# Input in three spans and query rows by identity products in an eight-core attention and expert kernel

## The edit

x comes in three spans (slot 0, slot 1, slots 2 and 3), each with its keys, and the steps of projection and splitting are placed by the plan. The query rows of slot 0 are no longer copied by DMA: products with rearranged identity matrices (`picks`) put them in PSUM and ScalarE copies them to `qs`. The rows of slot 1 are copied by SyncE's queue, those of slots 2 and 3 by SyncE's and GpSimd's. Small constants come as bf16 from ScalarE's queue. The fillers ahead of the projection are 26 in place of 40, and the 26 between projection and ring are gone. ScalarE in place of VectorE copies the turned maxima. GpSimd takes, of VectorE's steps, the low parts and key sums of the later spans and, for three slots, two steps at the end of attention (L922 and L927). The turn of a chain comes six ring units after its last unit, before it was four. The first two weight pieces are fetched at one point, and nine gate and up jobs in place of eight are done in two parts beside attention.

```diff
-AHEAD = 8
+AHEAD = 9
...
-BEFORE, BETWEEN, AMONG = 40, 26, 1
+BEFORE, AMONG = 26, 1
 FILLED = 24
-SPANS = 2
-KSPAN, QSPAN = T // SPANS, NTOK // SPANS
+SPAN_SLOTS = ((0,), (1,), (2, 3))
+SPANS = len(SPAN_SLOTS)
...
+OFF_VECTOR = {(7, "DVE"): 0.75, (8, "DVE"): 0.75}
...
-                sp.dma_start(xt[:, 0], xT[:, 0]).then_inc(x_loaded[0], 16)
-                sp.dma_start(xt[:, 1], xT[:, 1]).then_inc(x_loaded[1], 16)
-
                 for i in range(SPANS):
-                    for a in range(HA):
-                        sp.wait_ge(q_hi, i * HA + a + 1)
-                        for row in range(HIGH):
-                            copy_row(sp, i, a, row)
+                    cols = slice(KC * KAT[i], KC * KAT[i + 1])
+                    sp.dma_start(xt[:, cols], xT[:, cols]).then_inc(x_loaded[i], 16)
+                sp.dma_start(ident[:], ident_d).then_inc(ident_loaded, 16)
+
+                for a in range(HA):
+                    for row, part in enumerate(Q_PART):
+                        sp.wait_ge((q_hi, q_mid, q_lo)[part], HA + a + 1)
+                        copy_row(sp, 1, a, row)
...
                 maxima_rows(0)
+                high_copies(0)
                 maxima_rows(1)
-                sp.wait_ge(m_loaded[1], 16)
+                high_copies(1)
+                maxima_rows(2)
...
+                def pick(i, a, half):
+
+                    pe.wait_ge(picks_made, 1)
+                    if a == 1:
+                        pe.wait_ge(q_rest, half + 1)
+                    bank = pick_ps[i][a][half]
+                    for part, ready in enumerate((q_hi, q_mid, q_lo)):
+                        pe.wait_ge(ready, i * HA + a + 1)
+                        for h in range(HPICK):
+                            lhs = picks[:, part, half * HPICK + h].rearrange("p r d -> p (r d)")
+                            last = nc.tensor.matmul(bank[0:SROWS, h * P:(h + 1) * P], lhs, qp[i][a][:, part],
+                                                    start=(part == 0 and h == 0), stop=(part == PARTS - 1 and h == HPICK - 1))
+                    last.then_inc(q_picked, 1)
 
...
+                    if span_of(j) < PICKED:
+                        pe.wait_ge(rows_picked, 2 * (j * HA + a) + rows_half(unit) + 1)
...
                 keep_busy(misc, BEFORE)
                 pe.wait_ge(wqkv_loaded, 16)
-                for i in range(SPANS):
-                    project(i)
-                keep_busy(ring[0], BETWEEN)
...
+                nc.scalar.dma_start(identb[:].bitcast(F32), identb_d).then_inc(identb_loaded, 16)
                 nc.scalar.dma_start(pack[:], pack_d).then_inc(wqkv_loaded, 16)
+                nc.scalar.dma_start(signs[:].bitcast(F32), signs_d).then_inc(masks_loaded, 16)
+                nc.scalar.dma_start(ks[SROWS:MROWS, :].bitcast(F32), krow_d).then_inc(rows_loaded, 16)
+                nc.scalar.dma_start(qs[SROWS:XROWS, :, :].bitcast(F32),
+                                    qrow_d.unsqueeze(1).to_broadcast([CROWS, H, NTOK // 2])).then_inc(rows_loaded, 16)
...
+                def query_rows(i, a, half):
+                    heads = slice(a * HH + half * HPICK, a * HH + (half + 1) * HPICK)
+                    act.wait_ge(q_picked, 2 * (i * HA + a) + half + 1)
+                    nc.scalar.copy(qs[0:SROWS, heads, QAT[i]:QAT[i + 1]],
+                                   pick_ps[i][a][half][0:SROWS].rearrange("p (h t) -> p h t", h=HPICK)).then_inc(rows_picked, 1)
...
+                def turned(r):
+                    _, n, _ = RING[r]
+                    act.wait_ge(ring_ready, r + 1)
+                    nc.scalar.copy(mrow[:, n, :], ring[r % RB][0:PARTS * HH, 0:P]).then_inc(turn_copied, 1)
...
+                    if i:
+                        nc.scalar.activation(km[:, cols], krest[:, cols], ACT.Copy, scale=kab[:, 1:2]).then_inc(km_ready, 1)
...
+                by_head = identb[:].rearrange("p (d h) -> p h d", h=HH).unsqueeze(2)
+                for part in range(PARTS):
+                    rows = Q_PART.count(part)
+                    r0 = Q_PART.index(part)
+                    last = nc.vector.tensor_copy(picks[:, part, :, r0:r0 + rows], by_head.to_broadcast([P, HH, rows, HD]))
+                last.then_inc(picks_made, 1)
...
-                pool.wait_ge(x_loaded[0], 16)
-                pool.dma_start(qs[SROWS:XROWS, :, :], qrow_d.unsqueeze(1).to_broadcast([CROWS, H, NTOK])).then_inc(rows_loaded, 16)
-                pool.dma_start(ks[SROWS:MROWS, :], krow_d).then_inc(rows_loaded, 16)
-                pool.dma_start(identb[:], ident_d).then_inc(masks_loaded, 16)
-                pool.dma_start(signs[:], signs_d).then_inc(masks_loaded, 16)
-                pool.dma_start(ident[:], ident_d).then_inc(ident_loaded, 16)
-                for i in range(SPANS):
-                    for a in range(HA):
-                        for row in range(HIGH, len(Q_PART)):
-                            pool.wait_ge((q_hi, q_mid, q_lo)[Q_PART[row]], i * HA + a + 1)
-                            copy_row(pool, i, a, row)
...
                     if n == 2:
+                        for a in range(HA):
+                            for row in range(HIGH, len(Q_PART)):
+                                pool.wait_ge((q_mid, q_lo)[Q_PART[row] - 1], (SPANS - 1) * HA + a + 1)
+                                copy_row(pool, SPANS - 1, a, row)
                         pool.wait_ge(m_loaded[1], 16)
                         fetch(pool, 0)
+                        fetch(pool, 1)
...
+                def low_part(i, a):
+                    pool.wait_ge(q_mid, i * HA + a + 1)
+                    pool.wait_ge(q_rest, i * HA + a + 1)
+                    nc.gpsimd.tensor_tensor(qp[i][a][:, 2], qrest[i][a][:], qp[i][a][:, 1], ALU.subtract).then_inc(q_lo, 1)
...
+                def key_parts(i):
+                    cols = slice(KAT[i], KAT[i + 1])
+                    pool.wait_ge(km_ready, i + 1)
+                    pool.wait_ge(krest_ready, i + 1)
+                    nc.gpsimd.tensor_tensor(ks[0:SROWS, cols], krest[:, cols], km[:, cols], ALU.add).then_inc(ks_ready, 1)
...
+                    if step == 7:
+                        pool.wait_ge(rstd_ready, nth(j))
+                        nc.gpsimd.tensor_scalar(x1[:, o], buf(z, j)[:], mv[:, o, 0:1], rstd[:, o:o + 1], ALU.subtract,
+                                                ALU.mult).then_inc(x1_ready, 1)
+                    if step == 8:
+                        pool.wait_ge(hi_ready, nth(j))
+                        pool.wait_ge(x1T_ready, nth(j))
+                        nc.gpsimd.tensor_tensor(xr[1][:, :, at(j)], x1T[:, :, at(j)], xr[0][:, :, at(j)].bitcast(F32),
+                                                ALU.subtract).then_inc(lo_ready, 1)
```

More of the change, by code:

```diff
@@ L155, with span_of, rows_half @@
 JOB_OF = {i: n for n, (i, _, _) in enumerate(JOBS)}
+OFF_VECTOR = {(7, "DVE"): 0.75, (8, "DVE"): 0.75}
+def span_of(j):
+    return [j in slots for slots in SPAN_SLOTS].index(True)
+def rows_half(unit):
+    return int(max(h for h, _, _, _ in unit) >= HPICK)
 def attention_plan():
     wake = {"PE": 0.43, "ACT": 0.22, "DVE": 0.28, "POOL": 0.3}
[L163 to L166, removed]
+    fetch, to_strips, to_full = 6.0, 0.14, 0.19
+    carried = {("score", "turned"): 3.5, ("ring", "lo", 1): 5.0, ("ring", "lo", 2): 9.0, ("vturn", "vt"): 3.5, ("first cut", "turned"): 9.0, ("cut", "POOL"): fetch}
+    arrive = {("q", 1, 0): 0.5, ("q", 2, 0): 2.7, ("ring", 0): 4.0}
     finish = [(0, "PE", 0.43), (0, "DVE", 0.18), (1, "DVE", 0.4), (2, "PE", 0.22), (2, "ACT", 0.27), (3, "PE", 0.86),
@@ new lines, in attention_plan @@
+    free_bank = {(0, 1, 0): ("rest", 0, 0), (0, 1, 1): ("rest", 0, 1)}
+    for i in range(PICKED):
+        for a in range(HA):
+            for half in range(2):
+                add("pick", ("pick", i, a, half), "PE", 0.7, ("lo", i, a), *[free_bank[t] for t in [(i, a, half)] if t in free_bank])
+                add("rows", ("rows", i, a, half), "ACT", 0.6, ("pick", i, a, half))
+    add("vturn", ("vturn", 0), "PE", 0.06, ("vt", SPANS - 1), ("rest", 2, 0))
+    add("vs", ("vs", 0), "DVE", 0.2, ("vturn", 0))
@@ L178, in attention_plan @@
     for r, (kind, n, unit) in enumerate(RING):
         masks = 0 if kind == "turn" else sum(k0 + keys == (2 * CHAINS[n][0] + 2) * P for _, k0, keys, _ in unit)
-        needs = [("max", r - RB)] * (r >= RB) + [("split", n)] * (kind == "turn")
+        needs = [("max" if RING[r - RB][0] == "unit" else "turned", r - RB)] * (r >= RB) + [("split", n)] * (kind == "turn")
+        if kind == "unit":
+            j, a = CHAINS[n]
+            i = span_of(j)
+            needs += [("ks", i), ("rows", i, a, rows_half(unit)) if i < PICKED else ("lo", i, a)] + [("krest", 0), ("vt", 0)] * (r == RB - 1)
@@ L181, in attention_plan @@
         add("ring", ("ring", r), "PE", 0.22 + 0.06 * masks + 0.11 * AMONG * (RB <= r < FILLED), *needs)
```

(88 more changed lines are left out.)

225 lines of the change are left out of this document (141 added, 84 removed).

## The program it belongs to

```python
q = (x @ Wq).reshape(B, T, 16, 16).transpose(0, 2, 1, 3)
k, v = x @ Wk, x @ Wv                      # one head of 16
w = softmax(mask(einsum("bhqd,bkd->bhqk", q, k) * 0.25))
x = layernorm(x + merge(einsum("bhqk,bkd->bhqd", w, v)) @ Wo)
p = softmax(x @ gate.T); val, idx = top_k(p, 8)
# the last 4 experts of a token may be swapped for a similar one of its first 4
for e in range(32):
    g, u = split(x @ Wgu[e].T)
    y += (silu(g) * u) @ Wd[e].T * combine[:, e]
out = layernorm(x + y)
```

## The kernel as it stood

| what | us |
|---|---|
| time, median of 3 runs | 233.49 (233.36 to 233.85) |
| time of the profiled execution | 233.04 |
| its span on the slowest core (core 1) | 231.4 |
| TensorE busy in the span | 210.7 (91%) |
| VectorE busy | 154.2 (67%) |
| ScalarE busy | 102.5 (44%) |
| GpSimd busy | 84.9 (37%) |
| maxima, VectorE, 80 reductions | 50.9 |

### One profiled run, no edit

How to read it: one execution, slowest core, us unless ns; L and a number is a source line. 1 busy time by engine, 2 the same in 40 slices (tenths; PEclk the granted TensorE clock), 3 DMA queues, 4 the chain that set the end, 5 groups by cost and what they waited for, 6 DMA issues and landing times.

```text
span 231.4 us, 5866 instructions; the slowest of 8 cores (228.6 to 231.4 us)
## 1 busy us (share of the span) xinstructions
PE 210.7 (91%) x1728; PEld 157.3 (68%) x1728; DVE 154.2 (67%) x310; ACT 102.5 (44%) x199; POOL 84.9 (37%) x106
## 2 busy tenths in 40 slices
PE   6998996799998999999999989899999999999970
PEld 4765453365653455758989867678778888999960
DVE  0168987378999968311566971998755457988854
ACT  2162051657867667686224534233333224654400
POOL 0556225534758651000000637927042422345111
PEclk9999999589999999999999999999999999999995
DMA  5499356512252215430000252043100002200002
GB/s 139 131 143 147 36 153 168 136 42 71 69 134 78 69 16 93 114 94 3 3 3 0 48 159 68 11 129 76 61 3 0 3 0 72 58 13 0 0 3 92
DMA packets 8550, 15.26 MB, mean 66 GB/s; under 512 B 2253, under 2 KB 5453, under 8 KB 8520
## 3 DMA queue, kind: packets, MB, share of 16 engines
q1 hardware_dynamic: 6376, 8.44, 15.1%
q0 software_dynamic: 2000, 6.05, 12.4%
q10 hardware_dynamic: 144, 0.38, 0.7%
HBM read 13.53 MB, written 0.52 MB: 61 GB/s over the span
## 4 chain that ended last, share of the span: by engine, by line
PE 76%; DVE 8%; issue 7%; DMA 3%; POOL 2%; ACT 2%; DVEq 0%; POOLq 0%; ACTq 0%; SPq 0%
PE ring L661 21%; PE scored L661 17%; PE ring L542 8%; PE scored L567 6%; PE pv L591 6%; PE misc L517 4%; POOL prod L1168 2%; DMA stage<-in_guT 2%; PE ring L546 1%; PE misc L692 1%; PE misc L630 1%; PE pv L692 1%; DVE x L922 1%; DMA qs<-mrow 1%; PE misc L621 1%
## 5 line engine op out<-in xcount | busy, mean ns | idle before, releaser
L661 PE MATMUL scored<-xr,wg 128*128 128x512 f32 (+1 forms) x264 | 52.8, 349 | 3.6 <-DVE ga L1030 3.5
L886 DVE TENSOR_REDUCE mx<-ring 128x1 f32<-128x512 f32 (+1 forms) x80 | 50.9, 681 | 6.5 <-PE ring L542 4.9
L767 ACT ACTIVATE pr<-scored 128x512 f32<-128x512 f32 x72 | 38.8, 603 | 26.4 <-PE scored L569 11.9
L661 PEld LDWEIGHTS scored<-xr,wg 128*128 128x128 f32 x264 | 41.1, 188 | 11.0 <-issue 5.5
L661 PE MATMUL ring<-wd,hr 128*128 128x256 f32 x288 | 39.5, 295 | 0.0
L1153 POOL TENSOR_TENSOR wg<-stage,wg 128x768 fp32r<-128x768 f32 x16 | 29.2, 1832 | 24.5 <-ACT wg L821 24.5
L661 PEld LDWEIGHTS ring<-wd,hr 128*128 128x128 f32 x288 | 37.3, 190 | 0.8 <-issue 0.2
L542 PE MATMUL ring<-ks,qs 104*128 104x512 bf16 (+1 forms) x96 | 31.2, 354 | 2.8 <-DVE ks L873 1.0
L813 ACT CAST hr<-hf 128x512 fp32r<-128x512 f32 x24 | 14.8, 619 | 30.7 <-DVE hf L1044 23.5
L807 ACT ACTIVATE th<-scored 128x512 f32<-128x512 f32 (+1 forms) x29 | 14.6, 503 | 29.5 <-PE scored L661 24.1
L1030 DVE SCALAR_TENSOR_TENSOR ga<-th,scored 128x512 f32<-128x512 f32 (+1 forms) x29 | 16.3, 561 | 13.5 <-ACT th L807 13.4
(11 more groups left out here) (168 smaller groups left out, 247.7 us busy)
## 6 DMA issues: line engine op xcount, KB each, us to landing
stage<-in_guT POOLq DMA_DIRECT2D x8, 384.0 KB, 3.8
stage<-in_guT SPq DMA_DIRECT2D x8, 384.0 KB, 3.6
stage<-in_dT SPq DMA_DIRECT2D x5, 384.0 KB, 3.3
stage<-in_dT POOLq DMA_DIRECT2D x3, 384.0 KB, 3.9
xt<-in_xT SPq DMA_DIRECT2D x2, 512.0 KB, 7.3
qs<-qp SPq DMA_DIRECT2D x12, 64.0 KB, 5.5
qs<-qp POOLq DMA_DIRECT2D x12, 64.0 KB, 5.6
sel<-in_sel POOLq DMA_DIRECT2D x1, 576.0 KB, 6.2
```

The costliest lines, as they stand in the source:

```text
L661: last = nc.tensor.matmul(dst, lhs(a, c), rhs(b, c), start=(first and i == 0), stop=(stop and i == len(pairs) - 1))
L767: nc.scalar.activation(pr[x % NPR][:], scored[x % RB][:], ACT.Exp, scale=SCALE).then_inc(exp_done, 1)
L886: nc.vector.tensor_reduce(dst, bank[:, 0:len(unit) * keys].rearrange("p (n k) -> p n k", k=keys), AX.X, ALU.max).then_inc(ring_free, 1)
```

## Expected

The prediction took the maxima to pace the first 109 us. Its terms, 4 + 4.5 + 2.2 + 1 = 11.7 us at most, were counted at 60%, 7 us: 233.5 - 7 = 226.5 us, range 221 to 232.5.

## Timing with the edit

The edit cost 1.9% of the run time.

The change makes the kernel slower: the ratio to the kernel before is 1.0187, 95% interval 1.0167 to 1.0208, so 4.4 us on 233.5 us; the runs compared took 237.41, 238.28 and 238.33 us. In the other three runs of the changed kernel two or four cores had a mean clock of only 0.90 to 0.91; in the profiled one (246.07 us) cores 2, 3, 6 and 7 were granted 0.81 from 155 to 157 us on, until about 237 to 241 us, so what follows is read from cores 0, 1, 4 and 5, with spans of 231.7 to 234.9 us, and for 2, 3, 6 and 7 only up to the last product with the values.

What follows compares the result with a forecast made beforehand.

Steps and rivals of the forecast that it cites:

- one more job in narrow parts: Beside attention: one more expert job done in narrow parts, listed among the reasons part of the 11.7 us is lost; no own size.
- is TensorE's and stays: The experts' stretch behind attention: bound by TensorE, so its length was to stay unchanged.
- 7 us off the path up to the end of attention: Attention and the first expert jobs, first 109 us: 60% of at most 11.7 us was counted as gained, 7 us.
- The first product of the ring, 5 to 7 us earlier, 4 us of it to survive: Start of attention: a quarter of x, narrower splits, no row copy for slot 0; 5 to 7 us earlier, about 4 kept.
- The wait for the first weight piece, 4.5 us back: ScalarE at the first weight cut: TensorE has little to do for some 4.5 us; later cut, most of it back.
- The granted clock, 2.2 us back: TensorE in the 8 us behind that hole: clock 0.73 costs 2.2 us of work; without the hole it stays full.
- The step of 1.84 us off VectorE, 1 us: VectorE during attention: a step of 1.84 us leaves this engine, worth about 1 us.
- pace attention: First 109 us: the maxima pace the work, with VectorE waiting for keys and query rows before any score.
- The strongest way to the other side, near 236 us: GpSimd, behind its cuts, delivers late; engines wait in fixed order, clock falls in new gaps; near 236 us; slower: 0.11.

## Looking back

### Why the prediction was wrong

The forecast was 226.5 us (221 to 232.5), faster; measured was a loss of 4.4 us. The main cause of the loss is one that the forecast weighed only as "one more job in narrow parts": the change does nine of the experts' gate and up jobs in two parts in place of eight, and both the places of TensorE's routing products and those of VectorE's routing steps are counted from that number. With this constant alone put back the changed kernel took 233.58 us (0.9989 of before, 0.9953 to 1.0025); with it alone changed, the kernel before took 239.09 us (1.0228).

Two steps failed. The forecast said that the experts' stretch "is TensorE's and stays"; it grew from about 122 to 125 us on each of the four cores that were not at 0.81 there. And it counted 7 us off the path up to the end of attention; attention ended 0.4 us earlier in the mean, and with the constant put back, when the loss was gone, nothing of the 7 us was left in the time either.

- **How the constant costs.** VectorE's order has one full-width job less ahead of the first routing sum, so it stands there 8.16 us in place of 5.46, TensorE waits 3.67 us in one piece for a bank, and its clock then falls to half for 3.4 us, within the next twelve products. Also, the second routing product came 34.6 us behind attention's last product in place of 31.3, with one job of 2.8 us less left to cover the 22 us of the routing's chain. With VectorE's steps one job later the long wait went and 235.3 to 236.9 us were left; with the two products back at the places that eight jobs gave them, nine jobs kept, the cores without a stretch at 0.81 took 122 us again. That last result is read from four cores of one trace, and the kernel's time on that chip, 235.07 us and more, neither confirms nor denies it.
- **The first product of the ring, 5 to 7 us earlier, 4 us of it to survive.** It came 3.5 us earlier in the mean, 15.5 for 19.0 us. (The 20.50 us that the forecast started from is a later product on the chain; on that core the first one stood at 18.6.) Its place said little: the last projection product of the queries moved from 13.7 to 23.0 us, behind the first ring products, the 48 identity products took 3.6 us of TensorE on core 0, almost half of it at the lower clock, and the first product with the values came 5.3 us later.
- **The wait for the first weight piece, 4.5 us back.** That wait went, and GpSimd's queue of six copies and two fetches (4.5 us) ahead of one split took its place: TensorE stood still 2.8 us near 36 us. The term was also too large: the 4.5 us are a piece of the chain of waits, and TensorE itself had stood still for 2.3 to 3.3 us there. Between 30 and 50 us its time without work was 3.5 us before and 3.4 us after. With the split moved ahead of the copies and fetches, the wait for the piece came back (6.07 us on the chain).
- **The granted clock, 2.2 us back.** Behind the hole the clock fell again, to 0.50 for 3.2 to 3.4 us on every core, a loss of 1.7 us, where the kernel before had lost 1.7 us on three cores and 3.4 us on five. But a new fall came at the start (0.50 from 8.9 to 15.6 us on core 0), since TensorE had no work between its last filler and the weights, which landed at 10.0 us there. Together the clock cost 4.3 us up to the last values' product, in the mean of the cores, against 2.8 us before. The Trainium skill, "TensorE: Matmul & The Clock Gate", section "What's actually happening", says that the gate gives 1.2 GHz to an idle array and 2.4 GHz to a busy one. The traces agree: in the kernel before with the constant alone changed, six products of 512 columns took 2.90 us behind the wait, at 0.50, and 1.56 us at 1.00. With all 40 fillers the start kept 1.00 on seven of eight cores, but the runs took 238.0 to 238.3 us, no better.
- **The step of 1.84 us off VectorE, 1 us.** Only one of its four instances had that length; the others took 0.41 us, and on GpSimd each took 1.22 us. The long one ran beside a subtraction of GpSimd of 1.80 us (from 69.47 us) and ended just behind it. The Trainium skill, "SBUF — State Buffer", section "SBUF: two separate sides", says that VectorE in some modes and GpSimd take turns at one port pair, each for a whole instruction; this row fits it. VectorE's load fell from 42.3 to 37.6 us between 48 and 108 us on core 0 and moved nothing, as TensorE was busy for 57.5 of these 60 us before and 58.9 after. So the maxima did not pace attention from 48 us on, as the forecast had it.

Where the 4.4 us lie can be read from the spans. In the three runs compared a core took 2.9 us longer in the mean (233.36 us against 230.49 in twelve runs of the kernel before), close to the 3.1 us of the longer stretch less the 0.4 us of attention. The slowest core, which sets the time, stood 2.7 us above the mean of its run in place of 1.6, and the time beyond the slowest span grew by 0.3 us. Why the cores drift further apart is open. The traces with the same wait of 3.67 us show two things that could do it, as they did not hit all cores alike: 0, 1.7 or 3.4 us of lost clock behind the wait, and, with nine jobs in the kernel before or with 40 fillers, some 6 to 16 us at 0.81 between 160 and 178 us.

The strongest way to the other side, near 236 us, had the right kind of mechanism, fixed orders and clock falls in new gaps, but at another place and by another engine; that its time lies near the measured one is in part luck.

### What to carry to other kernels

When a constant of the schedule changes, look for all that is counted from it: steps of a side chain that are pinned to "n jobs in" slide together with it, and against what they wait for. In a fixed order, read each engine's place in it, not its load: an engine idle for 8 us was harmless by itself, and cost time through the one instruction behind its wait. And an earlier first product is no gain until the work that moved behind it has been added up. Nor is a piece of the chain of waits the time that the busiest engine would win: 4.5 us of chain stood over 2.3 to 3.3 us in which TensorE was without work.

### What the runs showed of the hardware

The same wait of TensorE cost very different amounts of clock. Behind 3.67 us without work near 146 us the clock fell to 0.50, and what that cost was 1.7 us on all eight cores of the changed kernel; 3.4 us on six cores and 1.7 on two in the kernel before with nine split jobs; 3.4 us on three cores, 1.7 on four and nothing on one with 40 fillers. A wait of 1.2 us a little earlier cost none on any core. One of 1.4 us cost 1.7 us on two cores of eight, in the run with VectorE's routing steps one job later.

Beside the two levels there is 0.81, and it comes to several cores at the same time. In the run of the kernel before with nine split jobs all cores fell to it near 161 us, some 13 us behind the wait, cores 0 to 3 until about 170 us and cores 4 to 7 until about 176. But the long wait is not needed for it: with eight split jobs and GpSimd's split moved ahead, on another chip, cores 0 to 3 were at 0.81 from 158 us for 13 to 15 us, and none had waited longer than 1.2 us behind attention. In the profiled run of the changed kernel cores 2, 3, 6 and 7 were at 0.81 from 155 to 157 us on and cores 0, 1, 4 and 5 at 1.00. With eight split jobs in the changed kernel no core showed it. What sets it off is open. The Trainium skill, "TensorE: Matmul & The Clock Gate", section "Seeing it yourself", tells of a limiter that takes a whole die to 13/16 of the clock, 0.81, once three of its cores run dense products, for as long as they do. The level agrees with these traces. The rest does not hold in them: eight cores ran at 1.00 through dense products for most of the span, and in one run only half the cores of each die were at 0.81.
